# Attention's value matmuls of a key tile in two halves of 256 queries, one behind each unit

## The edit

`weigh_values` gets a fourth argument: `None` does the whole key tile (512 queries), 0 or 1 does its first or second 256 queries. The counter `pv_done` goes up behind a whole tile or a second half. The halves are placed one behind each unit; key tile 0 remains whole behind unit 5, and so do some tiles in the last half of the kernel.

```diff
-            def weigh_values(b, h, kt):
+            def weigh_values(b, h, kt, part):
...
+                cols = slice(0, HALF) if part is None else slice(part * HALF // 2, (part + 1) * HALF // 2)
...
                 for head in range(HPS):
-                    mm = nc.tensor.matmul(head_sum[32 * head:32 * head + VW, :],
+                    mm = nc.tensor.matmul(head_sum[32 * head:32 * head + VW, cols],
                                           v_stage[:, slot, kt, head, :],
-                                          probs[:, HPS * (kt // 2) + head, kt % 2, :],
-                                          start=(kt == 0), stop=(kt == KT - 1))
-                mm.then_inc(pv_done, 1)
+                                          probs[:, HPS * (kt // 2) + head, kt % 2, cols],
+                                          start=(kt == 0), stop=(kt == KT - 1 and part != 0))
+                if part != 0:
+                    mm.then_inc(pv_done, 1)
...
-                        left = (0, 1) if last and h == HALVES - 1 else (1, 3)
-                        if k in left:
-                            if h > 0:
-                                weigh_values(b, h - 1, KT - 2 + left.index(k))
-                            elif not first:
-                                weigh_values(tb, HALVES - 1, KT - 2 + left.index(k))
-                        if k >= 5 and k % 2 == 1:
-                            weigh_values(b, h, (k - 5) // 2)
+                        if last and h == HALVES - 1 and k < 2:
+                            weigh_values(b, h - 1, KT - 2 + k, None)
+                        elif h > 0 and k < 4 and not (last and h == HALVES - 1):
+                            weigh_values(b, h - 1, KT - 2 + k // 2, k % 2)
+                        elif h == 0 and k < 4 and not first:
+                            weigh_values(tb, HALVES - 1, KT - 2 + k // 2, k % 2)
+                        if k == 5:
+                            weigh_values(b, h, 0, None)
+                        if k > 5:
+                            weigh_values(b, h, (k - 4) // 2, k % 2)
```

More of the change, by code:

```diff
@@ L812, in _ @@
             for kt in (KT - 2, KT - 1):
-                weigh_values(B - 1, HALVES - 1, kt)
+                weigh_values(B - 1, HALVES - 1, kt, None)
             pe.wait_ge(probs_ready, TOTAL_HALVES * EXPS)
```

## The program it belongs to

```python
q = proj(Wq, bq); k = proj(Wk, bk); v = proj(Wv, bv)         # B, L, 16 heads, 8
scores = jnp.einsum('bqhd,bkhd->bhqk', q, k) / scale
scores = scores + bias[None, :, None, :]                     # ALiBi, by key position
attn = jax.nn.softmax(scores, axis=-1)
out = jnp.einsum('bhqk,bkhd->bqhd', attn, v).reshape(B, L, D)
...
x = _layernorm(x + out @ Wo.T + bo)
x = _layernorm(x + mxfp4_linear(x))                          # both operands rounded to 4 bits by blocks of 32
```

## Where the time went without the edit

| | us |
|---|---|
| median of 3 runs | 738.69 (738.32 to 740.1) |
| the profiled execution, its own time | 739.49 |
| its span | 737.7 |
| TensorE (PE) busy | 665.9 (90%) |
| VectorE (DVE) busy | 660.5 (90%) |
| ScalarE (ACT) busy | 596.0 (81%) |
| GpSimd (POOL) busy | 222.7 (30%) |
| chain that ended last | PE 46%, DVE 43%, issue 5%, ACT 3%, POOL 3% |

### Profiler output for the unedited kernel

The page is one execution under the profiler, slowest core; times in us unless marked ns, Lnnn a source line. Parts: engine busy times, 40 slices in busy tenths (PEclk is TensorE's granted clock), DMA queues, the critical chain, the costliest instruction groups (busy, mean ns, idle before and its releaser), DMA issues.

```text
span 737.7 us, 12339 instructions
## 1 busy us (share of the span) xinstructions
PE 665.9 (90%) x4445; PEld 157.8 (21%) x4445; DVE 660.5 (90%) x829; ACT 596.0 (81%) x1137; POOL 222.7 (30%) x370
## 2 busy tenths in 40 slices
PE   8888899999999999999899999999899998899931
PEld 2311122221111121222211221222211121122220
DVE  4689799999999999999999999999999999996387
ACT  5767688888888888898888888898888888889910
POOL 4941610311012415450142414450142113330513
PEclk9969999999999999999999999999999999999965
DMA  3163003333041103342061103342051100000401
GB/s 89 46 168 78 13 16 101 101 75 86 16 116 51 30 16 102 101 101 59 16 144 52 31 16 102 101 100 60 17 116 52 44 2 17 16 16 17 122 21 29
DMA packets 35720, 45.30 MB, mean 61 GB/s; under 512 B 7774, under 2 KB 17893, under 8 KB 35660
## 3 DMA queue, kind: packets, MB, share of 16 engines
q1 hardware_dynamic: 35084, 44.38, 22.6%
q10 hardware_dynamic: 576, 0.14, 0.1%
HBM read 21.77 MB, written 22.74 MB: 60 GB/s over the span
## 4 chain that ended last, share of the span: by engine, by line
PE 46%; DVE 43%; issue 5%; ACT 3%; POOL 3%; POOLq 0%; DVEq 0%; ACTq 0%
DVE neg_max L987 35%; PE psum L572 18%; PE psum L625 17%; PE psum L609 4%; ACT probs L940 2%; PE psum L641 2%; DVE stats L1033 1%; PE psum L661 1%; PE psum L681 1%; PE psum L689 1%; DVE amax L1056 1%; POOL res L1487 1%; PE psum L650 1%; DVE shift_turned L995 1%; DVE moments L1039 0%
## 5 line engine op out<-in xcount | busy, mean ns | idle before, releaser
L987 DVE TENSOR_REDUCE neg_max<-psum 128x1 f32<-128x1024 f32 x488 | 577.4, 1216 | 31.0 <-PE psum L572 26.1
L940 ACT ACTIVATE probs<-psum 128x512 f32<-128x512 f32 x1024 | 533.6, 607 | 84.4 <-PE psum L609 84.0
L609 PE MATMUL psum<-q_stack,k_stack 53*128 53x512 bf16 x1024 | 332.4, 388 | 2.1
L572 PE MATMUL psum<-k_stack,q_stack 51*128 51x512 bf16 x976 | 292.5, 386 | 34.5 <-DVE neg_max L987 21.0
L625 PE MATMUL psum<-probs,v_stage 128*32 128x512 f32 x2048 | 274.9, 609 | 1.0 <-ACT probs L940 0.8
L572 PEld LDWEIGHTS psum<-k_stack,q_stack 51*128 51x128 bf16 x976 | 56.5, 95 | 348.7 <-DVE neg_max L987 279.5
L1342 POOL TENSOR_TENSOR shift_parts<-neg_max,zeros 128x16 bf16<-128x16 f32 x31 | 6.8, 220 | 346.3 <-DVE neg_max L987 346.0
L609 PEld LDWEIGHTS psum<-q_stack,k_stack 53*128 53x128 bf16 x1024 | 71.6, 94 | 84.3 <-ACT probs L940 78.9
L625 PEld LDWEIGHTS psum<-probs,v_stage 128*32 128x32 f32 x2048 | 40.5, 108 | 71.6 <-issue 55.6
L1370 POOL TENSOR_TENSOR v_stage<-v_full,bias_all 128x32 f32<-128x32 f32 x128 | 27.3, 254 | 0.0
L853 ACT ACTIVATE rest<-psum 128x1024 bf16<-128x1024 bf16 (+2 forms) x6 | 4.5, 743 | 25.2 <-PE psum L672 25.2
(11 more groups left out here) (123 smaller groups left out, 364.1 us busy)
## 6 DMA issues: line engine op xcount, KB each, us to landing
head_outputs<-heads_sb SPq DMA_DIRECT2D x32, 256.0 KB, 2.0
q_stack<-query_rows SPq DMA_DIRECT2D x30, 192.0 KB, 3.9
k_stack<-key_rows_scratch SPq DMA_DIRECT2D x30, 192.0 KB, 5.5
query_rows<-q_parts SPq DMA_DIRECT2D x18, 256.0 KB
key_rows_scratch<-k_parts SPq DMA_DIRECT2D x18, 256.0 KB
x_res<-in_x SPq DMA_DIRECT2D x4, 512.0 KB, 6.9
xT<-in_xt SPq DMA_DIRECT2D x3, 512.0 KB, 5.1
numer<-head_outputs SPq DMA_DIRECT2D x3, 512.0 KB, 4.8
```

What stands on the lines that cost most here:

```text
L572: mm = nc.tensor.matmul(max_slot(k)[:, kh, :], q_stack[rows, slot, head // 2, q0:q0 + 128], k_stack[rows, slot, head // 2, kh * 512:(kh + ...
L609: nc.tensor.matmul(ring(b, h, "exp", 2 * k + n), k_stack[rows, slot, head // 2, kt * 128:(kt + 1) * 128], q_stack[rows, slot, head // 2, q ...
L940: nc.scalar.activation(probs[:, k, n, :], ring(b, h, "exp", 2 * k + n), ACT.Exp)\
L987: nc.vector.tensor_reduce(neg_max[:, h % 2, column:column + 1], max_slot(k), op=ALU.max, axis=AX.XY, negate=True).then_inc(max_taken, 1)
```

## On the chip

New time over old: 0.9835, so faster.

| | before | after |
|---|---|---|
| median | 739.39 us (738.32 to 741.67, 4 runs) | 728.25 us (724.28 to 729.45, 4 runs) |
| span of the profiled execution | 737.7 us | 725.9 us |
| last reduction starts at | 675.1 us | 660.5 us |
| from there to the end | 62.6 us | 65.4 us |

The ratio after to before is 0.9835, 95% interval 0.9814 to 0.9856: faster by 1.65%. The span got 14.6 us shorter up to the last reduction and 2.8 us longer behind it.

What follows compares the result with a forecast made beforehand. The prediction took VectorE to set the pace mid-kernel, with TensorE nearly level. From 738.7 us it took 10 us for fewer VectorE stalls and added 2 us behind the last reduction: 730.7 us, forecast as 731 us, range 722 to 752 us.

Steps and rivals of the forecast that it cites:

- main term: Where projections and similar work fall between two blocks: VectorE's waits for TensorE fall about 40%, 10 us of 26.1 us.
- VectorE sets the pace in the steady stretches: Mid-kernel: VectorE needs 2.4 us per two units, 1.19 us per reduction; TensorE needs about 2.0 us.
- The cost of a half tile: On TensorE, per unit: values' matmuls for 256 queries take 0.57 us, half of 1.00 plus 0.07, making a unit 1.11 us.
- The way to the other side: Some 350 units: pieces cost 0.70 us or more, TensorE paces at 1.24 us, +17 us, about 752 us; slower: 0.33.
- one long stretch: On TensorE at projections and similar work: one block of 0.57 + 1.06 us replaces three; the buffered maximum absorbs more.
- The end: Behind the last reduction: TensorE's 1.11 us per unit shows against ScalarE's 1.04 us, 24 x 0.07, about 2 us lost.

## Review

### Why the prediction was right in its time and wrong in its main term

The forecast was 731 us with a range of 722 to 752 us, and faster as the likeliest; measured were 728.25 us against 739.39 us before. The time was right, but the gain came from another place than the one that was named, so that the sum came out near was luck: it had 10 us of gain from VectorE's stalls, which did not fall, and nothing from the stretches that gave the gain. (A "half" is below a half of a batch, 16 units; a "half tile" is 256 queries of a key tile, and a "block" is the values' matmuls that stand together.)

**The step that failed: VectorE sets the pace in the steady stretches, and the gain comes from its stalls at the other work.** It was taken from eleven reductions in 13.08 us with no gap in between. The forecast had VectorE's 26.1 us of waiting for TensorE fall by 10 us. It rose to 27.5 us, in 43 waits in place of 74. What fell was the busy time of VectorE's reductions, by 13.0 us, because they started closer together: 1.14 us apart in place of 1.14 and 1.26 us in turn. The gain came from the steady stretches, which were thought to give nothing: a half without other work went from 19.37 to 18.33 us, while the halves of 21.3 to 21.7 us, in which VectorE has other work and sets the pace, gained 0.2 to 0.3 us.

By batch, the 14.6 us up to the last reduction are 0.2 us ahead of the first, 7.1 us in the first, 3.4 us each in the second and the fourth, and only 0.4 us in the third, where a wait for a transfer took back 2.7 us. In the first batch VectorE has no tail of a batch before to do; whether that is all of its larger gain is open.

**The main cause.** Before the change two units took 2.40 us because of a circle through TensorE, ScalarE and the three banks of scores: with four scores' matmuls between two blocks of values' matmuls, the fourth had to wait for the first exponential behind the block, and the next block stood behind the fourth (0.43 + 0.65 + 0.32 + 1.00 = 2.40 us). Three kernels with one thing changed each show it. With whole tiles kept and only the exponentials shortened by a quarter of their queries (whose probabilities stay stale), the kernel took 0.9817 of the time before (725.55 us), as much as the change gave (0.9835). With whole tiles kept and only VectorE's reductions 0.13 us shorter (an eighth of the keys left out of the maximum), the pair of units stayed at 2.40 us, with 0.31 us of idle time on VectorE in each. With the half tiles back to back in the old place the kernel took 740.75 us (1.0027): splitting does nothing unless the half tiles stand apart. With a half tile behind each unit, a short block stands between two scores' matmuls and the next two. The circle no longer sets the pace: shortening the exponentials in the changed kernel too left its ratio at 0.9835 and took only 0.07 us off the steady half, where 16 reductions at VectorE's own 1.14 us now make up the 18.3 us. A fourth bank for the scores, which would open the circle as well, was not tried.

**The cost of a half tile was right.** It was estimated at 0.57 us, half of 1.00 us plus 0.07 us, and is 0.57 us in the trace; the unit was forecast at 1.11 us on TensorE and takes 1.10 to 1.11 us. The reason given, eight more matmuls and weight loads and one more switch, was too wide: sixteen matmuls back to back hold TensorE 1.01 us against 1.00 us for eight, so of the 0.07 us nearly all belongs to standing apart, to the way in and out of a block. The way to the other side, a half tile of 0.70 us or more, didn't come.

**Why the stalls did not fall.** The forecast had one long stretch, of a half tile and other work, replace three blocks in a row. In the timeline after, the stretch behind unit 5 reads:

```profile
332.64 1.06 PE L626 MATMUL psum<-probs,v_stage 128*32 128x512 f32 x8
...
334.17 0.64 PE L626 MATMUL psum<-probs,v_stage 128*32 128x256 f32 x8
334.74 0.84 PE L683 MATMUL psum<-wf_parts,rest 128*128 128x128 bf16 x12
...
336.06 0.64 PE L626 MATMUL psum<-probs,v_stage 128*32 128x256 f32 x8
```

Key tile 0 is whole there (1.00 us), then come a half tile with the other work behind it (0.57 + 0.78 us) and a half tile (0.57 us): 2.92 us over three units, where 1.00 + 0.78 + 1.00 us stood before. VectorE idles 0.66 us at this place, against 0.23 + 0.35 us before; at the second one, behind unit 12, 0.46 against 0.35 us. VectorE before, then after:

```profile
344.67 2.54 DVE L987 TENSOR_REDUCE neg_max<-psum 128x1 f32<-128x1024 f32 x2 [0.23 <-PE psum L572]
347.56 3.62 DVE L987 TENSOR_REDUCE neg_max<-psum 128x1 f32<-128x1024 f32 x3 [0.35 <-PE psum L572]
...
355.24 3.62 DVE L987 TENSOR_REDUCE neg_max<-psum 128x1 f32<-128x1024 f32 x3 [0.35 <-PE psum L572]
```

```profile
336.16 4.62 DVE L991 TENSOR_REDUCE neg_max<-psum 128x1 f32<-128x1024 f32 x4 [0.66 <-PE psum L572]
...
343.59 4.62 DVE L991 TENSOR_REDUCE neg_max<-psum 128x1 f32<-128x1024 f32 x4 [0.46 <-PE psum L572]
```

The second place on TensorE, before and after:

```profile
350.72 1.07 PE L625 MATMUL psum<-probs,v_stage 128*32 128x512 f32 x8
...
353.60 1.06 PE L625 MATMUL psum<-probs,v_stage 128*32 128x512 f32 x8
```

```profile
341.60 0.64 PE L626 MATMUL psum<-probs,v_stage 128*32 128x256 f32 x8
342.17 0.84 PE L683 MATMUL psum<-wf_parts,rest 128*128 128x128 bf16 x12
...
343.48 0.64 PE L626 MATMUL psum<-probs,v_stage 128*32 128x256 f32 x8
```

Before, the pair of units with the other work took 2.88 us in place of 2.40 us: the wait in the circle took in 0.3 of its 0.78 us. After, the unit with it takes 1.88 us in place of 1.11 us, with no wait left to take any of it in, and only 0.03 us per unit to catch up with VectorE's 1.14 us. That is the likely reason why the stalls did not fall; it was argued from these rows and not tried.

**The end was right in kind.** Behind the last reduction TensorE's 1.11 us per unit was to show against ScalarE's 1.04 us, for 2 us. Measured are 2.8 us: values' blocks start 1.10 us apart there after (680.13, 681.23, 682.34), for one unit each, and before 1.9 us apart on average for two (689.58 to 695.28, three steps). ScalarE was a little faster than the 1.04 us: before, 26 exponentials in a row took 12.87 us, 0.99 us for two.

Two rules of the Trainium skill bear on this. "Perfetto Trace Analysis", section Optimization Strategy, says that the same gap repeated over a stretch, on the engine that should be saturated, can mean that PSUM or SBUF has no room for the next tile. The trace agrees in part: a gap of 0.33 us repeats every 2.40 us, with three banks for four scores, but it is on ScalarE (81% busy); on VectorE, the busiest, the same stretch has only the 0.04 us that the view doesn't show. The same page, section Identifying the Most-Contended Engine, takes the engine with the highest occupancy as the bottleneck and has it optimized first. Here that would be VectorE (90%; TensorE, at 90% too, is not to be judged by its busy share, by that page), and in the steady stretch the measurement decides against it: 0.13 us off each reduction moved the half without other work by 0.01 us, 0.10 us off each exponential of ScalarE (81%) by 0.74 us. Over the whole kernel neither engine stands out: 62.5 us less busy time of the reductions gave 7.8 us, 99.5 us less of the exponentials 12.9 us, about an eighth of it each time.

### What to carry to other kernels

A busy row without gaps doesn't prove that its engine sets the pace: divide the row by its count and compare it with the closest spacing of the same instructions elsewhere (here 1.19 against 1.14 us). A wait of some hundredths of a microsecond behind every second instruction does not show as a gap. Where the period is longer than any engine's work, go around a ring of buffers: count how many uses fall between two long blocks. Here it was one more than there were buffers (four scores, three banks), and the block, the consumer's latency and the hand-over add up in a circle. There a block cut in two and spread out helped where the same cut left in place did not. To find which engine is in the circle, shorten each one's instruction a little and see which one the period follows.

### What the runs showed of the hardware

- VectorE's reductions of 1,024 columns, 1.21 us each in the records, start 1.14 us apart when the next operand is ready, and those of 896 columns (1.08 us) 1.01 us apart; the rest overlaps. So closer spacing shows as less busy time (577.4 to 564.4 us), not as less idle time.
- Float32 matmuls in four column groups, 32 columns of weights each: eight of 512 queries hold TensorE 1.00 us, sixteen of 256 back to back 1.01 us, eight of 256 between other matmuls 0.57 us.
- A transfer got dearer by its place in time. After, in batch 2, the 8 KB of shifts were issued 1.97 us behind a 512 KB load and took 4.25 us to land, 2.0 us before, when they were issued 3.58 us behind it. In both kernels the shifts landed just behind that load (load 4.7 us and shifts 2.0 us before, 5.9 us and 4.25 us after, each from its issue). TensorE waited 2.4 us for the transfer that follows on them, and that half took 23.22 us against 20.56 us before. The same half took 22.45 us with half tiles and shorter exponentials, and 20.1 to 20.6 us in the three kernels with blocks in the old place. What in the queues did it was not tried; in batch 1 the same half took 20.15 us.
